# Rows of the key and query slots interleaved over partitions 32 to 127

## The diff under test

Slot 0 stays on partitions 0 to 31. Row r of slot s (1 to 3) goes to partition 32 + 3r + s - 1 instead of 32s + r, for keys and queries alike, so each of these copies writes every third partition from 32 to 127. The constant `hsel` follows the new order. Sizes, counts and order of the copies are the same, and so are all operations of the engines. The copies to `qm` are as they were.

```diff
--- before.py
+++ after.py
@@ -258,6 +258,10 @@
             sp.dma_start(w[:, W1:WCOLS], weights[:, W1:WCOLS]).then_inc(ld_f, 16)
             sp.dma_start(xs[:, XC[2]:XC[3], :], x[:, XC[2]:XC[3], :]).then_inc(ld_x[2], 16)
 
+            def slot_rows(s):
+
+                return slice(0, R) if s == 0 else slice(R + s - 1, P, G - 1)
+
             def key_slots(n):
 
 
@@ -265,7 +269,7 @@
                 for part, done in enumerate((k_hi, k_split)):
                     sp.wait_ge(done, n // 2 + 1)
                     for s in (part, part + 2):
-                        sp.dma_start(ks[R * s:R * s + R, :, cols].bitcast(F32), khl[:, part, cols].bitcast(F32))\
+                        sp.dma_start(ks[slot_rows(s), :, cols].bitcast(F32), khl[:, part, cols].bitcast(F32))\
                           .then_inc(ks_loaded[n], 16)
 
             def slots(b, turn):
@@ -276,9 +280,8 @@
                     if part == 0:
                         sp.dma_start(qm[turn][0:R, :, :].bitcast(F32), qhl[turn % 2][:, 0, :].bitcast(F32))\
                           .then_inc(qm_loaded[turn], 16)
-                    for s in range(2):
-                        at = R * (2 * part + s)
-                        sp.dma_start(qs[turn][at:at + R, :, :].bitcast(F32), qhl[turn % 2][:, part, :].bitcast(F32))\
+                    for s in (2 * part, 2 * part + 1):
+                        sp.dma_start(qs[turn][slot_rows(s), :, :].bitcast(F32), qhl[turn % 2][:, part, :].bitcast(F32))\
                           .then_inc(qs_loaded[turn], 16)
 
 
@@ -1169,12 +1172,17 @@
             chunk_steps(pe, mlp, 1)
 
 
+def slot_row(p):
+
+    return p if p < R else (p - R) // (G - 1)
+
+
 def constants():
 
     ident = np.eye(P, dtype=np.float32)
     hsel = np.zeros((P, HG), np.float32)
     for p in range(P):
-        hsel[p, (p % R) // D] = 1
+        hsel[p, slot_row(p) // D] = 1
     vsel = np.zeros((P, 2, R), np.float32)
     for p in range(P):
         for a in range(2):
```

## The program it belongs to

```python
xq = layer_norm(x, qn_w, qn_b);  ctx = layer_norm(context, cn_w, cn_b)
q = (xq @ q_w).reshape(B, N, H, D)                  # B 16, N 256, H 16, D 8
kv = (ctx @ kv_w).reshape(B, M, 2, H, D)            # M 64
k, v = kv[:, :, 0], kv[:, :, 1]
attn = jnp.einsum('bnhd,bmhd->bhnm', q, k) * D ** -0.5
attn = jnp.where(xa_mask[:, None, :, :], neg, attn)
attn = jax.nn.softmax(attn, axis=-1)
out = jnp.einsum('bhnm,bmhd->bnhd', attn, v).reshape(B, N, C) @ proj_w + proj_b
x = x + out
h = layer_norm(x, n2_w, n2_b)
return x + gelu(h @ fc1_w + fc1_b) @ fc2_w + fc2_b
```

## Where the time went without the edit

| | |
|---|---|
| median of 3 runs | 213.64 us (213.04 to 214.77) |
| the profiled execution: time, span | 213.05 us, 211.2 us |
| TensorE matmuls busy | 176.4 us (84%) |
| VectorE, ScalarE, GpSimd busy | 130.4, 121.2, 101.3 us |
| granted TensorE clock, mean | 0.976 of full speed |
| DMA moved | 23.40 MB, mean 111 GB/s |
| chain that ended last | PE 73%, DVE 8%, DMA 7%, issue 5%, ACT 5% |

### Its profile

The page is one execution under the profiler, slowest core; times in us unless marked ns, Lnnn a source line. Parts: engine busy times, 40 slices in busy tenths (PEclk is TensorE's granted clock), DMA queues, the critical chain, the costliest instruction groups (busy, mean ns, idle before and its releaser), DMA issues.

```text
span 211.2 us, 4511 instructions
## 1 busy us (share of the span) xinstructions
PE 176.4 (84%) x1500; PEld 145.7 (69%) x1500; DVE 130.4 (62%) x350; ACT 121.2 (57%) x245; POOL 101.3 (48%) x86
## 2 busy tenths in 40 slices
PE   0046796929399999999988879989989999999984
PEld 0033485827288877788866857766679989998884
DVE  5499899854246777887776765857777631432111
ACT  6244487525447777787775664565589663355400
POOL 7410398635436887777884686722013222022200
PEclk9999999975969999999999999999999999999999
DMA  4997499999938656678763671300000110011102
GB/s 123 247 417 177 127 165 184 149 162 158 166 68 174 149 144 131 136 144 174 152 143 74 156 172 56 78 0 3 2 0 0 53 50 32 18 50 53 50 25 74
DMA packets 24113, 23.40 MB, mean 111 GB/s; under 512 B 2385, under 2 KB 22993, under 8 KB 23969
## 3 DMA queue, kind: packets, MB, share of 16 engines
q1 hardware_dynamic: 20672, 19.76, 42.5%
q10 hardware_dynamic: 3264, 3.15, 8.2%
q0 software_dynamic: 160, 0.30, 0.8%
HBM read 4.32 MB, written 2.10 MB: 30 GB/s over the span
## 4 chain that ended last, share of the span: by engine, by line
PE 73%; DVE 8%; DMA 7%; issue 5%; ACT 5%; SPq 1%; DVEq 0%; ACTq 0%
PE bank L895 69%; DMA ident<-in_ident 4%; DMA qm<-qhl 3%; PE bank L928 2%; PE bank L1098 2%; PE bank L954 1%; DVE cn L700 1%; ACT xn L473 1%; DVE stats L670 1%; DVE x L748 1%; ACT L605 1%; ACT pt L614 1%; DVE sa L644 0%; ACT ct L460 0%; DVE stats L765 0%
## 5 line engine op out<-in xcount | busy, mean ns | idle before, releaser
L350 POOL TENSOR_TENSOR km<-ks,hsel 32x1024 fp32r<-32x1024 f32 x16 | 30.1, 1885 | 39.2 <-PE bank L895 30.9
L740 DVE TENSOR_REDUCE mc<-bank 128x8 f32<-128x512 f32 x64 | 40.9, 681 | 8.2 <-PE bank L895 8.1
L555 ACT ACTIVATE pt<-bank 128x512 f32<-128x512 f32 x64 | 36.8, 597 | 6.6 <-PE bank L895 6.2
L895 PE MATMUL bank<-km,qm 128*128 128x256 f32 x128 | 28.9, 334 | 12.2 <-issue 8.6
L895 PE MATMUL bank<-qs,kbd 128*128 128x256 f32 x128 | 35.3, 303 | 1.5 <-ACT vraw L535 0.6
L895 PE MATMUL bank<-qm,rsel 128*128 128x256 f32 x128 | 33.5, 288 | 0.0
L614 ACT ACTIVATE pt<-bank,b 128x512 f32<-128x512 f32 x32 | 21.7, 690 | 19.3 <-PE bank L895 19.2
L427 POOL TENSOR_TENSOR cs<-x,row 128x512 f32<-128x512 f32 x8 | 10.3, 1290 | 45.1 <-DVE cn L846 31.7
L895 PEld LDWEIGHTS bank<-w,pt 128*128 128x128 f32 x256 | 29.7, 192 | 1.6 <-issue 1.0
L895 PEld LDWEIGHTS bank<-km,qm 128*128 128x128 f32 x128 | 20.4, 202 | 15.0 <-issue 13.3
L895 PE MATMUL bank<-w,pt 128*128 128x128 f32 x256 | 29.9, 275 | 0.9 <-DVE cn L846 0.9
(11 more groups left out here) (93 smaller groups left out, 274.3 us busy)
## 6 DMA issues: line engine op xcount, KB each, us to landing
qs<-qhl SPq DMA_DIRECT2D x64, 128.0 KB, 4.0
qm<-maskt ACTq DMA_DIRECT2D x12, 256.0 KB, 3.9
ks<-khl SPq DMA_DIRECT2D x16, 128.0 KB, 6.4
qm<-qhl SPq DMA_DIRECT2D x16, 128.0 KB, 2.8
out<-cn SPq DMA_DIRECT2D x7, 256.0 KB, 2.3
xs<-in_x SPq DMA_DIRECT2D x2, 512.0 KB, 7.2
xs<-in_x SPq DMA_DIRECT2D x1, 1024.0 KB, 11.0
qm<-maskt SPq DMA_DIRECT2D x4, 256.0 KB, 5.6
```

Source lines behind the costliest of these rows:

```text
L350: nc.gpsimd.tensor_tensor(km[par][0:R, :, :, :], ks[0:R, :, ds(M * b, M)].bitcast(F32).unsqueeze(2).to_broadcast([R, G, HG, M]), hsel[0:R, ...
L555: nc.scalar.activation(pt[par][:, 2 * k:2 * k + 2, :], t_bank[k % 2][:, :].rearrange("p (j n) -> p j n", j=2), ACT.Exp, scale=SCALE).then_ ...
L740: nc.vector.tensor_reduce(mc[par][:, t, RX + 8 * half:RX + 8 * half + 8], s_bank[k][:, :].rearrange("p (h m) -> p h m", m=M), AX.X, ALU.ma ...
L895: return nc.tensor.matmul(o, lhsT, rhs, start=start, stop=stop, **kw)
```

## Expected

The prediction took TensorE to set the pace from 66 us on, with gains only at two TensorE waits in 42 to 58 us: about 1.5 and 2 us earlier, 213.6 - 3.5 = 210.1 us, range 206.5 to 213.8.

## Timing with the edit

New time over old: 0.9698, so faster.

The changed kernel takes 206.66 us (205.49 to 207.18, median of 4 runs) where the kernel before takes 213.34 us in the same comparison: ratio 0.9698, 95% interval 0.9653 to 0.9743, that is 3.0% less. The profiled execution after has a time of 207.18 us and a span of 205.4 us, 5.8 us less than the 211.2 us before. Instructions and bytes are the same, packets differ by one.

The account below looks back on a forecast made before the run.

Parts of the forecast that it names:

- TensorE bounds the loop, so nothing is gained there: From 66 us on: TensorE busy in all 6.30 us between 72.3 and 78.6 us, so copies landing sooner gain nothing.
- The change acts where DMA is full: 42 to 58 us: DMA share 1.14 at 161 GB/s, TensorE busy 8.69 of 16 us; only there can it act.
- The spread copies are 20 to 30% faster: Slot copies written over 96 partitions instead of 32 neighbours: some 20 to 30% faster, from less crowding at the written partitions.
- First wait 1.5 us earlier: TensorE's 4.32 us wait before 46.06 us, fitting image 3's query copy: backlog drains about 1.5 us earlier.
- Second wait 2 us earlier: TensorE's 3.39 us wait before 58.15 us, for a query copy issued at 51.11 us: backlog drains about 2 us earlier.
- The issue on SyncE: Issue of the copies on SyncE: stays as it is and caps the gain; no size given.
- The other side, both queues colliding in the upper half: Spread copies meet mask copies in partitions 64 to 127; the two waits grow about 3 us, 216.5 us; slower 0.08.

## Looking back

### Why the prediction was right, and which term was too small

**The cause.** The kernel is 3.0% faster (206.66 us, ratio 0.9698) because in its first 60 us TensorE waits for copies from SBUF to SBUF, and these copies run faster when the rows that one copy writes lie in both halves of the partitions. One packet took 91.9 ns in the stretch 17 to 62 us before and 52.9 ns after. The two kernels are level at 35 us and 5.2 us apart at the end of the second wait (58.15 and 52.92 us). With the rows of two slots interleaved inside the upper half alone the time stayed (212.56 us, ratio 0.9992), and with blocks kept but successive query copies sent to alternate halves too (213.05 us, ratio 1.0027). With all four slots over all 128 partitions it fell further (204.40 us, ratio 0.9601). So it is neither a distance of two between rows nor the balance from copy to copy; what is left is the spread of a single copy over both halves. The two copies that TensorE waits for are not themselves changed: they go to `qm` and write 32 neighbouring partitions in both kernels, but they share the queue with the changed ones. The first landed in 6.1 us before and 2.8 us after, the second in 6.9 and 5.0 us.

**TensorE bounds the loop, so nothing is gained there: right.** An image takes 6.30 us of full TensorE both before and after, though the landing of a query slot copy in the steady stage fell from 4.1 to 3.3 us. With all 128 partitions used it fell to 2.9 us, and the loop still took 6.30 us an image.

**The change acts where DMA is full: right.** The predicted window, 42 to 58 us, had a DMA share of 1.14 before and 0.66 after. The crowding began earlier than the prediction named: the share was 1.13 at 168 GB/s in 32 to 42 us, and 0.59 at 180 GB/s after.

**The spread copies are 20 to 30% faster: right for the steady stage, too small for the crowded one.** In the steady stage the mean packet time fell by 17% (65.1 to 53.8 ns). Three of the five copies of an image are spread, so if the other two stayed as they were, that is some 29% for these, an estimate. In the crowded stretch, 17 to 62 us, the mean packet time fell by 42%, and the median landing of a key copy from 6.4 to 2.9 us. This is the term that was mis-sized. The prediction had read the low rate of the crowded stage (141 GB/s per share of DMA time, against 235 in the steady one) as crowding, but gave the copies one figure for both stages. Before, a packet took 91.9 ns in the crowded stretch and 65.1 ns in the steady stage; after, 52.9 and 53.8 ns, so the extra time of the crowded stretch went too.

**First wait 1.5 us earlier: mis-sized.** The matmul at its end starts 4.4 us earlier (46.06 to 41.63 us). The idle time before it fell from 4.32 to 1.05 us. The reading of this wait was right: the trace names only issue as its releaser, but the copy of the queries of image 3 to `qm` was issued at 39.89 us, took 6.1 us and so landed at 45.99 us, 0.07 us before the matmul; after the change it was issued at 38.74 us and took 2.8 us. So 1.15 us came from the earlier issue and 3.3 us from the shorter landing. The earlier issue matches a wait that the prediction did not name: before, TensorE stood 1.14 us until 36.87 us for the copy of image 2 to `qm`, issued at 31.46 us with a landing of 5.3 us; after, that copy took 3.0 us and no such wait is there.

**Second wait 2 us earlier: the copy was, the wait was not.** From the end of the first wait to the end of the second it is 12.09 us before and 11.29 us after, only 0.8 us less. The idle time before the second matmul is 2.99 us (3.39 us before). ScalarE's high part of the queries of image 4, which the copy reads, starts here:
```profile
50.70 0.38 ACT L488 ACTIVATE qhl<-bank 128x256 fp32r<-128x256 f32 x1 [0.26 <-PE bank L895]
```

```profile
46.57 0.38 ACT L491 ACTIVATE qhl<-bank 128x256 fp32r<-128x256 f32 x1
```

From the end of the first wait to this point it is 4.64 us before and 4.94 us after, 0.30 us more. From there to the issue of the copy it is 0.41 us before (51.11 us) and 1.21 us after (47.78 us), 0.80 us more. The landing took 6.91 us before and 5.02 us after, 1.89 us less, close to the 2 us of the prediction. Together that is 0.8 us less. The issue on SyncE, which the prediction named as a cap, became one with the change: before, the copy was issued as soon as the queries were there; after, they were there at 46.95 us, and the copy stood until 47.78 us behind eight key copies of 0.60 us or more each.

The 0.30 us hide two larger parts. After its long idle time before 46 us TensorE was granted 0.50 of full speed in 46 to 50 us, the lower level of 1.2 GHz, and 0.75 in 50 to 54 us; after the change it had 1.00 and 0.94 there (and 1.00 in 42 to 46 us):
```profile
46.00:50.00 4.00, 3.94 (x17) 3.92 (x18) 1.98 (x3) 1.20 (x4) 0.04 (x1) 0.50 1.14 168
...
50.00:54.00 4.00, 4.00 (x41) 2.41 (x40) 1.02 (x2) 2.21 (x6) 4.00 (x3) 0.75 1.16 143
```

```profile
46.00:50.00 4.00, 3.92 (x47) 2.57 (x45) 1.66 (x5) 3.13 (x9) 3.81 (x3) 1.00 1.05 214
...
50.00:54.00 4.00, 1.08 (x7) 1.09 (x8) 1.33 (x3) 0.95 (x2) 1.47 (x2) 0.94 0.89 187
```

So TensorE's own work up to the queries of image 4 fell from 4.6 to 3.0 us, but a new wait of 1.95 us at 44.77 us, for the normalised x of image 4 from ScalarE, took that back and more. Behind the second wait the clock falls in both kernels (0.60 in 58 to 62 us before, 0.64 in 54 to 58 us after), so nothing is gained there.

The predicted sum was 3.5 us (210.1 us). Measured were 5.2 us at the end of the second wait (4.4 and 0.8 us where the prediction had 1.5 and 2), of 5.8 us in the span and 6.7 us between the medians, nearly twice the forecast. Direction and mechanism were right; that the stated range, 206.5 to 213.8 us, still holds the 206.66 us, at its very edge, is in part luck.

**The other side, both queues colliding in the upper half: it did not come.** The mask copies land in 3.9 us before, after the change, and with all slots over 128 partitions.

**Whose copies.** With the query copies alone spread the kernel took 210.01 us (ratio 0.9889), with the key copies alone 209.21 us (ratio 0.9794). Both kernels multiply wrong rows of queries and keys with each other, with the same work as the others. The 16 key copies are a fifth of the slot copies and are all issued in the first 50 us; by the ratios they bring more than the query copies, though the two intervals (0.9742 to 0.9846 and 0.9829 to 0.9949) just overlap.

**What the trace does not show.** No view tells which of the 16 DMA engines writes which rows, so the place of the crowding is inferred from the five layouts. The Trainium skill ("SBUF — State Buffer", "Door 1: The DMA port swizzle") says that DMA reaches partitions 0 to 63 through eight ports and 64 to 127 through eight others, of about 27.2 GB/s each. By that page of the Trainium skill, blocks of 32, the interleave inside the upper half and the alternate blocks all let 16 engines write through eight ports, and only the other two layouts reach more; the five packet times of the steady stage agree (65.1, 63.9 and 64.0 ns for the first three, 53.8 and 42.7 ns for the other two). An estimate from the same page of the Trainium skill, for the mean packet of 910 bytes (3.35 MB / 3680): two engines on a port give 910 / 13.6 = 67 ns, one engine on a port 910 / 27.2 = 33 ns; the trace has 65.1 ns before and 42.7 ns over 128 partitions, where one copy in five (that to `qm`) still writes 32 neighbours. The 91.9 ns of the crowded stretch lie above both figures, and no run shows what makes them up. A layout that reaches both halves with neighbouring rows was not run, so whether it is the halves as such or the number of ports in use at one time stays open. So does a distance of three or more between rows, which 32 rows at equal steps cannot have without reaching both halves.

### What to carry to other kernels

When a copy inside SBUF writes fewer than 128 partitions, look at which partitions these are: 32 rows spread evenly over all 128 landed in 2.5 us where 32 neighbours took 4.0 us, for the same bytes and packets, and in this kernel it takes a slice with a step and a reordered constant (and, for slot 0, one more reader to move: `km` still read partitions 0 to 31 in that run). Spreading inside one half, or sending neighbouring copies to different halves, left the time of the kernel as it was. Ask first whether a stage waits for its copies: here the gain came from the first 60 us, where the DMA share stood above 1 from 32 to 58 us, and the faster copies were worth nothing in the loop that TensorE bounds.

### What the runs showed of the hardware that was not expected

- A DMA share above 1 was no sign of much data moved: 32 to 42 us had 1.13 at 168 GB/s before, and 0.59 at 180 GB/s after. Nor does it take two queues: in 39.8 to 40.4 us of the kernel before only SyncE's queue had packets, and the share was 1.105.
- A copy can gain from a change that does not touch it: the copy of image 3 to `qm`, with 32 neighbouring partitions written in both kernels, took 6.1 us to land before and 2.8 us after.
- A late start can cost nothing. With two slots interleaved in the upper half the profiled execution was 2.25 us late at 35 us, after a granted clock of 0.60 in 20 to 32 us, and stood at 57.34 us where the kernel before stood at 58.15 us, since both wait there for the same copy.
- A shorter wait gave clock back, but no time. TensorE was granted 0.50 in the 4 us after the idle time of 4.32 us, and 1.00 in 42 to 46 us after one of 1.05 us, and the work up to the next queries took 3.0 instead of 4.6 us; a new wait of 1.95 us for another engine used it up. With all slots over 128 partitions an idle time of 1.61 us before 41.93 us was followed by a granted clock of 0.52 in 42 to 46 us.
